# Routed scatters held back until the attention's last exponential

### What does this kernel compute?

```python
x = x + 0.5 * _L0_ffn_ref(_layernorm(x))
x = x + _L0_attn_ref(_layernorm(x))
x = x + 0.5 * _L0_ffn_ref(_layernorm(x))
x = x + 0.5 * _L1_ffn_ref(_layernorm(x))     # routed, stage 3
x = x + _L1_attn_ref(_layernorm(x))
x = x + 0.5 * _L1_ffn_ref(_layernorm(x))     # routed, stage 5
...
buf = jnp.zeros((E + 1, capacity, d)).at[e_s, p_s].set(xf[tok])[:E]   # rows scattered to the experts
h = silu(einsum('ecd,edh->ech', buf, wg)) * einsum('ecd,edh->ech', buf, wu)
out_e = einsum('ech,ehd->ecd', h, wd)
```

### What does the change do?

Ahead of the first scatter of a routed stage, GpSimd waits until the attention of the stage before it has finished its last exponential (`ITERS * STEPS` is 512). The three chunks whose slots are ready by then are scattered from that moment on, and the last chunk's scatters follow them in the same queue.

```diff
                 for j in range(NT * TOPK):
+                    if j == 0:
+                        pool.wait_ge(AS[1 if i == 3 else 4].exps, ITERS * STEPS)
                     if j % (TPC * TOPK) == 0:
                         pool.wait_ge(DS.slots, j // (TPC * TOPK) + (1 if i == 3 else NCH + 1))
                     nc.gpsimd.indirect_dma_start(XD, bass.IndirectOffsetOnAxis(srow[:, j:j + 1], 0), XNW[:, j // TOPK, :],
```

### Where does the old version spend its time?

How to read it: one execution, slowest core, us unless ns; L and a number is a source line. 1 busy time by engine, 2 the same in 40 slices (tenths; PEclk the granted TensorE clock), 3 DMA queues, 4 the chain that set the end, 5 groups by cost and what they waited for, 6 DMA issues and landing times.

```text
span 1658.6 us, 23338 instructions
## 1 busy us (share of the span) xinstructions
PE 1366.4 (82%) x8564; PEld 512.4 (31%) x8564; DVE 656.3 (40%) x1906; ACT 1099.8 (66%) x1401; POOL 311.3 (19%) x326
## 2 busy tenths in 40 slices
PE   6749999999999965999815699999989999489991
PEld 5321112122122122667612111211211211256761
DVE  6631123614614626444367212161261251634345
ACT  1349999999999940233303699999999999122320
POOL 0000000030020121466600000003012012046662
PEclk9769999999999985999958799999999999799996
DMA  6395000000000000355433820000000000025553
GB/s 222 121 225 133 1 1 1 4 25 1 6 23 1 6 13 6 93 160 152 135 124 76 206 66 1 1 3 26 1 8 20 1 8 12 0 63 155 151 140 135
DMA packets 99899, 104.77 MB, mean 63 GB/s; under 512 B 13705, under 2 KB 84439, under 8 KB 99552
## 3 DMA queue, kind: packets, MB, share of 16 engines
q1 hardware_dynamic: 89280, 88.11, 19.1%
q0 software_dynamic: 10240, 13.31, 2.4%
q10 hardware_dynamic: 288, 2.10, 0.4%
HBM read 65.35 MB, written 44.11 MB: 66 GB/s over the span
## 4 chain that ended last, share of the span: by engine, by line
ACT 43%; PE 27%; DVE 14%; DMA 7%; issue 3%; SPq 3%; POOL 1%; POOLq 0%; DVEq 0%; ACTq 0%
ACT RB L1152 43%; PE PS L1351 6%; PE PS L1530 6%; DMA RB<-expert_rows 5%; PE PS L1542 3%; PE PS L1340 3%; DVE X L1023 2%; PE PS L1367 2%; PE PS L1519 1%; POOL expert_rows L501 1%; SPq L347 1%; DMA Qt<-q_parts 1%; PE PS L1257 1%; PE PS L1392 1%; DVE RA L580 1%
## 5 line engine op out<-in xcount | busy, mean ns | idle before, releaser
L1152 ACT ACTIVATE RB<-PS 128x1024 f32<-128x1024 f32 x1024 | 945.2, 1346 | 63.9 <-PE PS L1340 62.2
L1351 PE MATMUL PS<-RB,VQ 128*9 128x512 f32 x4096 | 543.6, 603 | 15.9 <-DVE RA L764 14.8
L1340 PE MATMUL PS<-Qt,Kt 50*128 50x512 bf16 x2048 | 381.8, 391 | 80.7 <-DMA Qt<-q_parts 27.6
L501 POOL DMA_INDIRECT expert_rows<-RA,gsl x128 | 125.2, 978 | 1185.1 <-DVE gsl L938 824.2
L1340 PEld LDWEIGHTS PS<-Qt,Kt 50*128 50x128 bf16 x2048 | 89.8, 93 | 598.4 <-ACT RB L1152 558.2
L510 POOL DMA_INDIRECT weighted_terms<-RB,DI x192 | 183.2, 954 | 134.2 <-issue 100.0
L764 DVE COPY RA<-PS 128x512 f32<-128x512 f32 x32 | 22.1, 691 | 444.0 <-PE PS L1351 443.8
L1177 ACT ACTIVATE RB<-PS 128x320 f32<-128x320 f32 x128 | 56.0, 437 | 156.1 <-PE PS L1530 156.1
L1530 PE MATMUL PS<-RB,WRING 128*128 128x320 f32 x512 | 156.6, 449 | 0.0
L1351 PEld LDWEIGHTS PS<-RB,VQ 128*9 128x9 f32 x4096 | 60.9, 88 | 160.8 <-issue 133.7
L768 DVE RECIPROCAL RS<-RS 128x512 f32<-128x512 f32 x32 | 107.3, 3353 | 1.1
(11 more groups left out here) (227 smaller groups left out, 850.0 us busy)
## 6 DMA issues: line engine op xcount, KB each, us to landing
RB<-expert_rows SPq DMA_DIRECT2D x64, 204.0 KB, 2.8
WRING<-in_L_ffn_wg_dram SPq DMA_DIRECT2D x64, 128.0 KB, 2.1
WRING<-in_L_ffn_wu_dram SPq DMA_DIRECT2D x64, 128.0 KB, 2.2
WRING<-in_L_ffn_wd_dram SPq DMA_DIRECT2D x64, 128.0 KB, 2.2
RB<-weighted_terms SPq DMA_DIRECT2D x16, 512.0 KB, 7.6
expert_rows<-Z SPq DMA_DIRECT2D x1, 6528.0 KB, 20.0
Qt<-q_parts SPq DMA_DIRECT2D x32, 200.0 KB
Kt<-k_parts SPq DMA_DIRECT2D x32, 192.0 KB
```

Source lines behind the costliest of these rows:

```text
L501: nc.gpsimd.indirect_dma_start(XD, bass.IndirectOffsetOnAxis(srow[:, j:j + 1], 0), XNW[:, j // TOPK, :], None, bounds_check=ROWS - 1, oob_ ...
L1152: nc.scalar.activation(PR[:, n % PRING, :], PS[:, slot:slot + 2, :].rearrange("p a b -> p (a b)"), ACT.Exp).then_inc(s.exps, 1)
L1340: last = nc.tensor.matmul(PS[:, 2 * (n % RSLOT) + side, :], Kt[r0:r0 + Q_ROWS, 2 * q + p, P * kt:P * kt + P], Qt[r0:r0 + Q_ROWS, NCH * q + ...
L1351: last = nc.tensor.matmul(PS[32 * j:32 * j + VW, ACC, :], VQ[:, kt, 4 * (it % QUADS) + j, :], PR[:, (2 * m + j // 2) % PRING, CH * (j % 2) ...
```

### How long did it take before?

| what | before |
|---|---|
| median of 3 runs | 1657.13 us (1654.96 to 1658.07) |
| the profiled execution: its time, its span | 1660.55 us, 1658.6 us |
| TensorE matmuls busy | 1366.4 us (82%) |
| ScalarE busy | 1099.8 us (66%) |
| VectorE busy | 656.3 us (40%) |
| GpSimd busy | 311.3 us (19%) |
| the scatters to the experts, line 501 | 128, 125.2 us busy |
| chain that ended last, exponentials (line 1152) | 43% of the span |

### What did the forecast say?

The prediction took ScalarE to bound the kernel where the change acts. Last scatters starting 9.4 and 26.2 us later sum to 35.6 us, perhaps one more for an idle TensorE, giving 1693 us, between 1687 and 1700.

### Faster or slower?

New time over old: 1.0269, so slower.

| | before | after |
|---|---|---|
| median of 8 runs each | 1654.28 us (1653.04 to 1658.07) | 1699.20 us (1694.41 to 1703.2) |
| ratio, 95% interval | | 1.0269 (1.0252 to 1.0285) |
| span of the profiled execution | 1658.6 us | 1696.9 us |

The kernel became slower by 45 us; the interval is worth 41.7 to 47.1 us of 1654.28. The two traced spans lie only 38.3 us apart, because the traced execution of before took 1660.55 us, 6 us more than the median of its kernel; the table further down counts by the traces.

What follows compares the result with a forecast made beforehand.

Steps and rivals of the forecast that it cites:

- That the loops gain nothing: Both attention loops: scatters beside the exponentials cost nothing (0.93 us each without, 0.92 with), so removing them gives nothing back.
- That the end of the scatters is on the path: Both routed stages: the last scatter's landing releases the expert rows' loads; it starts 9.4 and 26.2 us later.
- Perhaps one more for a TensorE that idles longer ahead of the experts.: Ahead of the experts: longer TensorE idling adds perhaps one us beyond the 35.6 us of later scatters.
- The sum: Both routed stages together: last scatters 9.4 and 26.2 us later, 35.6 us in all, perhaps one more.
- The rival: Loops: exponentials 0.75 instead of 0.92 us without scatters, worth 22 us; tail: 0.97 us steps; about 1642 us; chance faster 0.02.
- Its price of 7 us for the train: Tails, within the faster-kernel case: a scatter train without pauses steps by 0.97 us and costs 7 us in all.

### Why was the prediction right?

It said 1693 us, 1687 to 1700; the median is 1699.2 us, near the upper end. The direction and the mechanism were right; that the number fell within the range is in part luck. The forecast was 36 us on top of 1657.13 us, a median of three runs of the kernel before; eight runs gave 1654.28 us, and the kernel became 44.9 us slower. Moved down by the 2.85 us between these two medians, the forecast would have been 1690 us and its upper end 1697.

*That the loops gain nothing.* Right. They take 487.64 and 483.29 us with scatters beside them and 487.67 and 483.15 us without. The traces of the other runs spread by more than that: without scatters the first loop takes 486.6 to 487.7 us and the second 481.6 to 483.2, so a gain of up to 1.7 us in the second is not excluded.

*That the end of the scatters is on the path, and that 64 scatters from the last exponential on end 9.4 and 26.2 us later.* Right; this is the main cause: the last scatter of each routed stage starts later, and the first expert with it. The last scatter started 71.97 and 55.24 us behind the last exponential before, and 82.10 and 81.59 us after: 10.1 and 26.4 us, 36.5 against the forecast 35.6. GpSimd issues a scatter of 128 rows each 1.28 us, so 48 need 61 us, and the last chunk's chain that was to hide them lasts 52 us in the first stage and 35 in the second, from the last exponential to the slots. Three runs confirm it. With the hold released 32 exponentials sooner, so that the 48 end before the slots are there, the kernel took 1654.78 us against 1655.16 for before. With the hold in one stage alone it took 1669.78 (first) and 1682.66 us (second): the stage with the shorter chain pays more.

*"Perhaps one more for a TensorE that idles longer ahead of the experts."* The mechanism was right and the term too small, and no row stood behind it. After 11 and 28 us without a product TensorE ran the first expert at a granted clock of 0.50. From its first product to its first store the first expert took 3.13 us longer than in the trace of before in the first stage and 0.62 in the second, 3.75 in all. In the second the kernel before loses part of it too: its products there take 4.11 us where 2.42 is their time at the full clock, after TensorE had waited 3.42 us. With 10 and 28 extra products that kept TensorE busy through the gaps the first expert was back at the full clock, 3.1 and 2.3 us shorter, and the kernel took 1690.5 us; 1.7 of these 5.4 us are lost in before as well.

*The sum.* By the two traces 36.5 us of scatters and 3.75 of clock are 40.2; the other stretches differ by up to 1.8 us either way and add up to -1.9, which gives the 38.3 between the spans. The medians differ by 44.9, with an interval of 41.7 to 47.1, and so by 6.6 more than the spans: the traced execution of before lay 6.3 us above the median of its kernel, that of after 0.4. Which stretches are shorter in the other executions of before no trace shows.

*The rival, a faster kernel of about 1642 us: scatters that hold up the exponentials, and a train that steps by 0.97 us.* Neither occurred: the exponentials kept their pace, and the step stayed at 1.28 us in a train of 64. Its price of 7 us for the train was that of the second stage alone: in the first, at a step of 0.97 us, the last of the 16 scatters behind the slots would have started 15 shorter steps and so 4.7 us earlier than before.

### What carries over to other kernels?

Work that runs beside a loop whose bounding engine it doesn't touch can be free, as the scatters were here (a loop of 487.64 us with them, 487.67 without); before moving it, compare the loop's pace with it and without it in the trace of the kernel as it stands. If it is moved into a tail, set its length (count times step, pauses included) against the chain that is to hide it, for each place by itself: here 48 scatters of 1.28 us are 61 us, against chains of 52 and 35. And a gap that opens ahead of TensorE can cost more than its length, since the work behind it may begin at the lower clock: 3.1 us here, after 11 us without a product.

### What did the runs show of the hardware?

GpSimd's indirect DMAs kept their step however many followed one another: 1.28 us from start to start for 128 rows of 544 bytes, in a train of 16 and of 64, beside a loop, beside VectorE's chain, and beside nothing; single steps in the trains are up to 1.66 us. 128 of them are busy for 125.2 us before and 125.4 after. The Trainium skill says that VectorE can lock GpSimd out of the memory in which it writes its descriptors, in a 2-port mode (DMA: Bandwidth & Descriptors, section SWDGE vs HWDGE vs iDMA). The trace of after shows next to no slowing: the 40 scatters beside VectorE's dense chain in the first stage are busy for 39.6 us, 0.99 each, where most take 0.97. Whether VectorE was in that mode then no run here shows.

VectorE's chain pays little. From the last exponential to the written slots it took 52.0 us alone and 52.6 us with 40 scatters beside it in the first stage. In the second it took 35.2 us alone. With 26 to 28 scatters beside it, it took 35.3 us in the changed kernel and 36.5 in three variants of it, where TensorE's granted clock over the chain was lower too (0.63, against 0.71 and, in the chain alone, 0.66). How much of these 1.3 us the scatters cost stays open.
